# Low parts of queries and keys by a diagonal product into the projection's bank, stored by ScalarE

## The edit

ScalarE still makes `a_HI`. TensorE then multiplies it by a diagonal fp16 matrix `a_dg` (the identity with its rows scaled by `cst`) and adds the product to the projection that still stands in the bank. ScalarE stores the bank as `a_QS` or `a_KS`. The product and the store stand in slots 1 and 3, where VectorE's store stood; VectorE makes the two diagonals once at the start. `a_qk` now counts two products for each projection.

```diff
+        a_dg = rA.take("a_dg", 128, F16).rearrange("p (k n) -> p k n", k=2)
...
+            for k in range(2):
+                e.tensor_scalar(a_dg[:, k], ident16[:], a_cst[:, k:k + 1], None, ALU.mult).then_inc(sem("id16"), 1)
...
+        def a_lower_tensor(t, G, k):
+
+            t.wait_ge("id16", 3)
+            t.wait_ge("a_hi", 2 * G + k + 1)
+            mm(t.e, PS[:, AUX, :], a_dg[:, k], a_HI[k], start=False).then_inc(sem("a_qk"), 1)
+
         def a_project_scalar(a, G, k):
             a.wait_ge("ld_cst", 16)
-            a.wait_ge("a_qk", 2 * G + k + 1)
-            a.wait_ge("a_st", 2 * G + k - 1)
+            a.wait_ge("a_qk", 4 * G + 2 * k + 1)
...
-        def a_project_vector(v, G, k):
-            out = (a_QS, a_KS)[k][G % 4]
-            v.wait_ge("ld_cst", 16)
-            v.wait_ge("a_hi", 2 * G + k + 1)
-            v.wait_ge("a_sc", 8 * (G - 3))
-            stt(v.e, out, a_HI[k], a_cst[:, k:k + 1], PS[:, AUX, :], ALU.mult, ALU.add).then_inc(sem("a_st"), 1)
+        def a_store_scalar(a, G, k):
+            a.wait_ge("a_qk", 4 * G + 2 * k + 2)
+            a.wait_ge("a_sc", 8 * (G - 3))
+            copy(a.e, (a_QS, a_KS)[k][G % 4], PS[:, AUX, :]).then_inc(sem("a_st"), 1)
...
@@ a_tensor
                 a_project_tensor(t, 0, k)
                 hold(t, ACC, (16, 8)[k])
+                a_lower_tensor(t, 0, k)
...
                     if s in (0, 2) and p + 1 < NG:
                         a_project_tensor(t, p + 1, s // 2)
+                    if s in (1, 3) and p + 1 < NG:
+                        a_lower_tensor(t, p + 1, s // 2)
...
@@ a_scalar
                 a_project_scalar(a, 0, k)
+                a_store_scalar(a, 0, k)
...
+                    if s in (1, 3) and p + 1 < NG:
+                        a_store_scalar(a, p + 1, s // 2)
...
@@ a_vector
-            for k in range(2):
-                a_project_vector(v, 0, k)
...
-                    if s in (1, 3) and p + 1 < NG:
-                        a_project_vector(v, p + 1, s // 2)
```

More of the change, by code:

```diff
@@ L24 @@
 SHARED = {
-    "e_km": ("a_qk", 32), "e_kp": ("a_hi", 32), "e_vm": ("a_st", 32), "e_vp": ("a_vp", 4), "e_qm": ("a_v", 4),
+    "e_km": ("a_qk", 64), "e_kp": ("a_hi", 32), "e_vm": ("a_st", 32), "e_vp": ("a_vp", 4), "e_qm": ("a_v", 4),
     "e_q": ("a_mt", 128), "e_sm": ("a_mx", 128), "e_ms": ("a_mg", 16), "e_ng": ("a_mrow", 16), "e_mk": ("a_q2", 16),
@@ L263, in build @@
         a_rec = rA.take("a_rec", 32)
+        a_dg = rA.take("a_dg", 128, F16).rearrange("p (k n) -> p k n", k=2)
+        assert rA.word <= 32160, rA.word
         rA = Room(nc, 38944)
@@ L298, in a_load_vector @@
             e.tensor_copy(ident16[:], ident[:]).then_inc(sem("id16"), 1)
+            v.wait_ge("ld_cst", 16)
+            v.wait_ge("id16", 1)
+            for k in range(2):
+                e.tensor_scalar(a_dg[:, k], ident16[:], a_cst[:, k:k + 1], None, ALU.mult).then_inc(sem("id16"), 1)
         def a_load_out_vector(v):
@@ L339, in a_split_gpsimd @@
                 p.wait_ge(f"ld_xt{b}", 16)
-                p.wait_ge("a_qk", 8 * (b - 1) if b > 2 else 0)
+                p.wait_ge("a_qk", 16 * (b - 1) - 1 if b > 2 else 0)
             e.tensor_copy(x[:, 0], w).then_inc(*p.step())
```

## The program it belongs to

```python
q, k, v = (jnp.transpose(qkv[:, :, i], (0, 2, 1, 3)) for i in range(3))   # 16 heads of 8
scale = DIM ** (-0.5)                                                      # DIM = 128
dots = jnp.einsum('bhid,bhjd->bhij', q, k) * scale
attn = jax.nn.softmax(dots, axis=-1)
out = jnp.einsum('bhij,bhjd->bhid', attn, v)
```

## Where the time went without the edit

| What | Before |
| --- | --- |
| Time, median of 3 runs (lowest to highest) | 1722.1 us (1721.47 to 1723.83) |
| The profiled execution: its time, its span | 1721.14 us, 1719.4 us |
| Busy over the span: TensorE, VectorE, ScalarE, GpSimd | 1501.6, 1212.3, 910.1, 694.4 us |
| 100 to 150 us: TensorE, VectorE, ScalarE busy, granted clock | 42.44, 42.83, 35.12 us, 0.97 |
| 150 to 200 us: the same | 39.78, 44.75, 33.65 us, 0.97 |
| 200 to 250 us: the same | 39.80, 40.48, 34.29 us, 0.93 |
| One reduction for the maxima (VectorE, L407), one exponential (ScalarE, L444), mean | 1226, 1024 ns |
| First maxima product, last one | begin at 15.4 us, 249.0 us |

### Its profile

The page is one execution under the profiler, slowest core; times in us unless marked ns, Lnnn a source line. Parts: engine busy times, 40 slices in busy tenths (PEclk is TensorE's granted clock), DMA queues, the critical chain, the costliest instruction groups (busy, mean ns, idle before and its releaser), DMA issues.

```text
span 1719.4 us, 41752 instructions
## 1 busy us (share of the span) xinstructions
PE 1501.6 (87%) x18044; PEld 808.2 (47%) x18044; DVE 1212.3 (71%) x2245; ACT 910.1 (53%) x1269; POOL 694.4 (40%) x732
## 2 busy tenths in 40 slices
PE   8887888999999999999978877888889899898985
PEld 4222223333334334333424544777777687664442
DVE  7889877988757774767617668575776666474766
ACT  1676675777757675876671433554445544342220
POOL 1111031566555554665570107447675556000000
PEclk8899999999999999999998989999999999879998
DMA  4000003332222331422301000000000001000000
GB/s 154 1 1 1 1 1 111 100 86 80 80 72 71 84 102 38 106 84 72 88 15 64 1 1 13 15 16 16 3 15 16 15 4 51 37 2 1 7 7 13
DMA packets 32408, 70.65 MB, mean 41 GB/s; under 512 B 5328, under 2 KB 7056, under 8 KB 31968
## 3 DMA queue, kind: packets, MB, share of 16 engines
q1 hardware_dynamic: 32224, 67.98, 13.7%
HBM read 47.45 MB, written 20.51 MB: 40 GB/s over the span
## 4 chain that ended last, share of the span: by engine, by line
PE 57%; DVE 28%; ACT 8%; issue 6%; POOL 1%; DMA 0%; SPq 0%; ACTq 0%; DVEq 0%; POOLq 0%
PE ps L159 55%; DVE a_MX L407 5%; DVE b_mx L863 2%; ACT b_X L923 1%; PE ps L227 1%; PE ps L1551 1%; DVE st L171 1%; DVE sq L206 1%; ACT d_L L168 1%; DVE b_rd L1033 1%; DVE b_VL L798 1%; DVE d_XE L1674 1%; DVE d_KV L1628 1%; POOL b_EL L941 1%; DVE st L197 1%
## 5 line engine op out<-in xcount | busy, mean ns | idle before, releaser
L941 POOL TENSOR_TENSOR b_EL<-b_X,b_EH 128x1024 f16<-128x1024 f32 x160 | 341.2, 2133 | 235.5 <-ACT b_EH L168 235.5
L923 ACT ACTIVATE b_X<-ps 128x1024 f32<-128x1024 f32 x160 | 163.6, 1022 | 118.6 <-PE ps L159 117.2
L1737 POOL TENSOR_TENSOR d_tmp<-d_G,d_XI 128x31 f32<-128x31 f32 (+15 forms) x248 | 128.5, 518 | 194.4 <-DVE d_G L1666 175.6
L863 DVE TENSOR_REDUCE b_mx<-ps 128x2 f32<-128x1024 f32 x128 | 156.0, 1219 | 52.4 <-PE ps L159 50.7
L168 ACT ACTIVATE b_EH<-b_X 128x1024 f16<-128x1024 f32 x160 | 169.1, 1057 | 34.4 <-PE ps L159 23.2
L159 PE MATMUL ps<-b_M,b_S 128*128 128x512 f16 (+1 forms) x768 | 178.4, 386 | 2.4 <-ACT b_X L923 2.4
L407 DVE TENSOR_REDUCE a_MX<-ps 128x2 f16<-128x1024 f32 x128 | 155.3, 1226 | 28.8 <-PE ps L159 27.5
L444 ACT ACTIVATE a_E<-ps 128x1024 f32<-128x1024 f32 x128 | 131.1, 1024 | 77.1 <-PE ps L159 76.4
L1740 POOL TENSOR_TENSOR d_XI<-d_XI,d_tmp 128x31 f32<-128x31 f32 (+15 forms) x248 | 140.8, 568 | 19.4
L426 POOL TENSOR_TENSOR a_QS<-a_QS,a_MR 128x512 f16<-128x512 f16 x16 | 18.5, 1154 | 217.2 <-ACT a_MR L168 213.2
L159 PEld LDWEIGHTS ps<-b_M,b_S 128*128 128x128 f16 (+1 forms) x768 | 55.3, 98 | 101.2 <-issue 40.4
(11 more groups left out here) (324 smaller groups left out, 3435.0 us busy)
## 6 DMA issues: line engine op xcount, KB each, us to landing
b_S<-s_xk SPq DMA_DIRECT2D x48, 336.0 KB, 6.5
b_M<-s_xq SPq DMA_DIRECT2D x48, 256.0 KB, 5.1
s_xk<-b_Hk SPq DMA_DIRECT2D x16, 336.0 KB, 2.2
s_xk<-b_Lk SPq DMA_DIRECT2D x16, 336.0 KB, 2.4
s_xq<-b_Hq SPq DMA_DIRECT2D x16, 256.0 KB, 2.0
s_xq<-b_Lq SPq DMA_DIRECT2D x16, 256.0 KB, 2.0
d_XI<-eye SPq DMA_DIRECT2D x8, 512.0 KB, 3.6
f_w<-f_w SPq DMA_DIRECT2D x1, 2048.0 KB, 7.9
```

Source lines behind the costliest of these rows:

```text
L863: last = v.e.tensor_reduce(b_mx[:, 0, :, n], PS[:, bk:bk + 2, :], AX, ALU.max)
L923: a.e.activation(b_X[k % 2], PS[:, bk:bk + 2, :], ACT.Exp, scale=0.125).then_inc(sem("b_ex"), 1)
L941: last = p.e.tensor_tensor(b_EL[k % 6], b_X[k % 2], b_EH[k % 6], ALU.subtract)
L1737: e.tensor_tensor(tm, a, x, ALU.mult).then_inc(*p.step())
```

## Timing with the edit

The kernel needs nearly the same time, 0.45% less.

The kernel after takes 1712.98 us (median of 8 runs, 1709.34 to 1717.6), the kernel before 1720.91 us (median of 8, 1719.19 to 1724.11). The ratio is 0.9955, with a 95% interval of 0.9939 to 0.997: the change makes the kernel faster by 0.3% to 0.6%, 5 to 10 us. A second measurement gave 1713.42 against 1718.93 us and a ratio of 0.9972 (0.9954 to 0.999).

The account below looks back on a forecast made before the run. VectorE and TensorE were taken to set the first attention's pace in turns, the limit moving to TensorE. 19 us exposed, minus 9 us of TensorE (most exposed) and about 1 us at the start: 9 us gained, 1713 us, range 1703 to 1727.

Parts of the forecast that it names:

- The store leaves the chain and TensorE takes the lead: First attention: VectorE's low-part stores, about 9.9 us of the chain from 120 us on, go; the limit moves to TensorE.
- TensorE's product costs about 9 us, most of it exposed: First attention: 32 added fp16 matmuls of 512 columns at 0.28 us each, mostly exposed once TensorE leads.
- Of 23.6 us, 80% are exposed, 19 us: First attention: VectorE loses 32 stores, 23.6 us in all, of which 80%, 19 us, was taken as exposed gain.
- two slots with stores of a plain round nearly balanced: First attention: two such slots take 3.2 us on VectorE, 3.0 on TensorE, 3.3 with the product; little is won there.
- The start is about 1 us later: Start of the kernel: the path becomes product, copy, product, copy, which loses about 1 us.
- the 9 us of the forecast: Whole kernel: net gain from 19 us exposed, minus 9 us of TensorE, most exposed, and about 1 us at the start.
- VectorE falls from 43 to 39 of 50 us: First attention: VectorE's busy time falls from about 43 to 39 of each 50 us; TensorE's rises from 41 to 43.
- The way to the other side: Projection's bank hand-overs: TensorE stops 0.5 us at each of 32 behind ScalarE's exponentials; 16 us lost, about 1729 us; slower 0.18.

## Afterwards

### Why the prediction met the total with one term too large and others missing

The prediction said 1713 us (1703 to 1727), from 19 us won by taking VectorE's stores away, 9 us lost by the product on TensorE and 1 us lost at the start. The kernel takes 1712.98 us. That the two agree so closely is luck, as the points below show.

The main cause of the outcome is this: VectorE no longer makes its 32 stores, and that is worth more than TensorE's 32 added products cost. With the store given back to VectorE and the product kept, the kernel took 1731.7 us, slower than the 1718.9 us of before beside it; with the store on ScalarE and no product it took 1708.9 us, and the change took 1713.4 us. At the start of the attention's last group, VectorE's relief and TensorE's product weigh about 13 and 9.5 us. The difference is small, and what TensorE's clock gave beside it in the attention is no smaller, as told below.

Where VectorE finishes a round (eight reductions for the maxima) last, the two stores of 0.74 us shorten it; where TensorE does, the two products lengthen it. The two clearest rounds with a normalization went from 17.70 and 18.58 us to 14.84 and 14.85, the first two rounds, in which TensorE has no scores yet to make, from 11.47 and 17.24 to 10.32 and 15.07, and a plain round, in which VectorE has nothing else but the denominators, from 12.94 to 13.54 us. Two stores are 1.5 us; what goes beyond that in the longest of these gains is for the most part TensorE's clock, told below. With the change made in five of the rounds alone, plain rounds took 12.94 us again, the others still 14.84 and 14.85, and the last group of the attention began 10.8 us ahead of before, against 3.5 us with the change everywhere.

The two and the clock account for the attention, 5.1 us of the 8.2 us between the two profiles at the end (4.4 of 7.1 in a second pair). The rest arises behind it and is not explained. One kernel also bounds what is shown: the change with its start delayed, so that its attention ended with that of before, took 1714.0 us in the median, against 1721.1 us of before beside it.

Point by point:

- **The store leaves the chain and TensorE takes the lead.** Right. VectorE's wait for TensorE before its maxima rose from 24.3 to 39.2 us between 60 and 250 us, and the store's 6.0% of the chain are gone.
- **TensorE's product costs about 9 us, most of it exposed.** Right. A product took 0.32 us of the stream, where the prediction had 0.28; with the products taken out of the changed kernel the last group began 9.35 us earlier, and with products added to a kernel that stores on VectorE 9.99 us later. Of the 9.35 us, 1.36 us fall before the first reduction, which the prediction counted as a term of its own.
- **Of 23.6 us, 80% are exposed, 19 us.** This is the step that failed. With the store moved to ScalarE and no product, the last group began 12.85 us earlier, and with the product in both kernels 13.49 us earlier, 54 to 57% of 23.6 us, and part of that is clock. The prediction itself held the reason: it found two slots with stores of a plain round nearly balanced (3.2 us on VectorE, 3.0 on TensorE) and yet let four fifths of all stores count. In a plain round the relief alone is worth 0.04 us (12.94 to 12.90).
- **The start is about 1 us later.** Right: 15.86 to 16.61 us, 0.75 us.
- **So at the last group the terms give 3.5 us, not the 9 us of the forecast.** Another 1.6 us come by the last score product: the trace of before has TensorE's clock at 0.91 between 268 and 286 us in both profiles, those of after at 1.00, and 0.09 of 18 us are those 1.6 us. The relief is not needed for that: the kernel with the product and VectorE's store ran the stretch before its own last score product (276 to 294 us) at 1.00 too. The last 3 us of the profiles' difference (5.1 us at the last score product, 8.2 us at the end) come behind the attention. The lead is still 4.8 us at the first addition of a stage of the fourth part of the model that the change does not touch, and 8.6 us at its last one; that stage took 464.5 to 473.0 us in eight profiles of six kernels. In a second pair of profiles 4.4 us at the last score product became 6.1 us before this stage and 7.2 us behind it. The sum had no term for the clock or for the stages behind. It met the total by luck: the exposed share was put too high by about 6 us, and these stretches gave 5.
- **VectorE falls from 43 to 39 of 50 us.** Its own numbers give 38, as 23.6 us over some 235 us are 5 of 50; measured are 39.7, 41.1 and 38.3 us in the three stretches of 50 us from 100 to 250 us. Nothing in the sum rests on it.
- **The way to the other side, TensorE waiting for a late ScalarE at the hand-over of the bank.** It did not come. TensorE's matmuls waited 5.6 us for ScalarE's two stores between 60 and 250 us, where they had waited 3.7 us for VectorE's, and the added products themselves waited 0.4 us for ScalarE in all. With the products taken out again a plain round got 0.64 us shorter, which is the time of two products in the stream and leaves nothing for the hand-over.

A term that the prediction did not name is the clock. In the round from 128.7 us on, one with a normalization (round 8), one profile of before shows a granted clock of 0.90 and 17.70 us, the other 1.00 and 16.36 us. The first of them, in order of time (start us, us, engine, line, what):

```profile
138.03 1.15 POOL L426 TENSOR_TENSOR a_QS<-a_QS,a_MR 128x512 f16<-128x512 f16 x1 [13.62 <-ACT a_MR L168]
138.25 0.95 DVE L213 TENSOR_SCALAR st<-st 128x4 f32<-128x4 f32 x1
138.40 0.58 PE L159 MATMUL ps<-a_QS,a_KS 32*128 32x512 f16 x2 [1.02 <-DVE a_MX L407]
138.91 1.94 PE L159 MATMUL ps<-a_E,a_VA 128*32 128x512 f32 x8
```

The same place in the other profile:

```profile
138.89 0.39 PE L159 MATMUL ps<-a_QS,a_KS 32*128 32x512 f16 x2 [1.02 <-DVE a_MX L407]
139.21 1.06 PE L159 MATMUL ps<-a_E,a_VA 128*32 128x512 f32 x8
```

The eight products with the values take 1.94 us in the first and 1.06 us in the second. The granted clock between 139 and 141 us is 0.50 in the first and 1.00 in the second: TensorE is at its lower level, 1.2 instead of 2.4 GHz. The Trainium skill, "TensorE: Matmul & The Clock Gate", section "What's actually happening", knows these two levels and no other; the trace agrees, with 0.50 and 1.00. Before it fell, TensorE had stood still for VectorE again and again, the last time for 1.02 us. The other profile has the same wait of 1.02 us and no fall, so that what decides between them is not shown.

In the round from 192.5 us on (round 12), before was at 0.82 in both profiles and took 18.58 us, while a kernel with the product and VectorE's store took 16.30 us at 1.00. So some 2.2 us of the 3.7 us that the change gains there are clock, and 1.5 us are the stores. That kernel had no relief, so the clock can stay up without it. It goes the other way too: between 161.89 and 176.67 us, its round 10, the kernel after is at 0.90 and takes 14.78 us, where before took 13.50 us at 1.00. These stretches of the lower level (1.3, 2.2 and 1.6 us won) are as large as the whole lead of 5.1 us at the last score product: at one and the same clock, relief and product would about cancel each other there (my estimate from these differences).

### What to carry to other kernels

When two engines lead in turns, work moved from one to the other is worth about its full length where the first is last (1.5 us for two stores of 0.74 us here), nothing where they are level (0.04 us), and costs its full length where the second is last (0.60 us for two products). So count it round by round, from the window of each round (length, busy time of both engines, granted clock), not by a share of the whole, and move it only in the rounds where it pays: with five of sixteen groups changed, the lead at the last group was three times that of all sixteen (10.8 against 3.5 us). Read the granted clock of each round before you put its difference down to the work moved. And a lead at the end of a stage is a forecast of the lead at the end of the kernel only to within what the later stages scatter by, here several microseconds.

### What the runs showed of the hardware

- In the kernel before, in the second line of the fence that begins at 138.03 us above, VectorE's operation on 128x4 numbers takes 0.95 us beside an addition of GpSimd that runs until 139.18 us, and ends with it (139.20). In the kernel after the same operation, 0.51 us ahead of GpSimd's addition, takes 0.15 us:

```profile
138.80 0.15 DVE L213 TENSOR_SCALAR st<-st 128x4 f32<-128x4 f32 x1
...
139.31 1.16 POOL L435 TENSOR_TENSOR a_QS<-a_QS,a_MR 128x512 f16<-128x512 f16 x1 [12.86 <-ACT a_MR L168]
```

  The Trainium skill, "SBUF — State Buffer", section "Who interferes with whom", says that such an operation of VectorE and one of GpSimd can ask for the same pair of ports, and that the second to come is blocked until the first is done. The trace agrees. Relieving VectorE moved the two apart here (with the store back on VectorE the operation took 0.85 us), 0.8 us that no count of busy time shows as idle. The round did not get shorter by them on top of the stores: at full clock it went from 16.36 to 14.84 us, 1.52 us.
- A PSUM bank of 512 columns is stored as fp16 by ScalarE in 597 ns and by VectorE's plain copy in 690 ns; VectorE's store with the product in it took 738 ns.
- The lower level of TensorE's clock comes and goes with the same program: round 8 of before ran at 0.90 in one profile and at 1.00 in the other, 1.34 us apart.
